# Expert weights staged one matrix at a time between token blocks, and cast on VectorE alone

## The diff under test

`wstage` casts the whole matrix on VectorE; GpSimd casts no weights any more, and the waits on its semaphore are gone. The calls are spread: after block 0 of expert `e` its own down matrix is staged, after block 2 the gate matrix of expert `e + 1`, after block 3 its up matrix; none after block 1. `D0` is staged between the down-projections of the last two steps rather than behind both.

```diff
--- before.py
+++ after.py
@@ -257,7 +257,6 @@
 
             CAST_T = {}
             cast_last = [0]
-            cast_last_v = [0]
 
             def wstage(m, retire_tkt, src=None, kind=None, slot=None):
                 nonlocal n_sx
@@ -266,35 +265,23 @@
                     slot = m % 5
                 nch, wch = (8, 512) if kind == "gu" else (4, 1024)
                 if cast_last[0]:
-                    SY.wait(sgp, cast_last[0])
-                    SY.wait(sv, cast_last_v[0])
+                    SY.wait(sv, cast_last[0])
                 else:
                     SY.wait(sv, PHASE_A_V)
                 SY.op("dma_start",
                       out=xt_buf[:, :].rearrange("p (c t) -> p c t", c=nch),
                       in_=src).inc(sx, 16)
                 n_sx += 1
-                G.wait(sx, 16 * n_sx)
-                if retire_tkt:
-                    G.wait(spe, retire_tkt)
-                for c in range(nch // 2):
-                    kk = G.op("tensor_copy",
-                              warena[:, slot * 4096 + c * wch:
-                                     slot * 4096 + (c + 1) * wch],
-                              xt_buf[:, c * wch:(c + 1) * wch])
-                gt = kk.inc(sgp, 1)
                 V.wait(sx, 16 * n_sx)
                 if retire_tkt:
                     V.wait(spe, retire_tkt)
-                for c in range(nch // 2, nch):
+                for c in range(nch):
                     kk = V.op("tensor_copy",
                               warena[:, slot * 4096 + c * wch:
                                      slot * 4096 + (c + 1) * wch],
                               xt_buf[:, c * wch:(c + 1) * wch])
-                vt = kk.inc(sv, 1)
-                CAST_T[m] = (gt, vt)
-                cast_last[0] = gt
-                cast_last_v[0] = vt
+                CAST_T[m] = kk.inc(sv, 1)
+                cast_last[0] = CAST_T[m]
 
             XNT_RDY = [0] * 5
             XT_FREE = [0] * 5
@@ -554,8 +541,7 @@
                     if m < 4:
                         T.wait(sw[m % 4], 16)
                     else:
-                        T.wait(sgp, CAST_T[m][0])
-                        T.wait(sv, CAST_T[m][1])
+                        T.wait(sv, CAST_T[m])
                 for pr in (2 * half, 2 * half + 1):
                     banks = (4, 5) if pr % 2 == 0 else (6, 7)
                     for bank in banks:
@@ -660,11 +645,16 @@
                     V.drain()
                     prev_inter[k] = V.op("tensor_copy", ibuf[:, :],
                                          t1_sb[:, :]).inc(sv, 1)
-                if tb == 3:
-                    for j in range(3):
-                        m = 3 * (e + 1) + j
-                        if 4 <= m < 3 * (E + 1):
-                            wstage(m, RETIRE.get(m - 5))
+                if tb == 0:
+                    m = 3 * e + 2
+                elif tb == 2:
+                    m = 3 * (e + 1)
+                elif tb == 3:
+                    m = 3 * (e + 1) + 1
+                else:
+                    m = -1
+                if 4 <= m < 3 * (E + 1):
+                    wstage(m, RETIRE.get(m - 5))
 
             for it in range(5):
                 emit_tile(it)
@@ -677,13 +667,12 @@
             emit_tile_post(3)
             for k in range(3, len(steps)):
                 emit_step(k)
+            dsrc = dmat.rearrange("(c p) d -> p c d", p=128)
             down_group(len(steps) - 2, 0)
             down_group(len(steps) - 2, 1)
+            wstage("D0", RETIRE[3 * E - 2], src=dsrc[:, 0:4, :], kind="d", slot=1)
             down_group(len(steps) - 1, 0)
             down_group(len(steps) - 1, 1)
-
-            dsrc = dmat.rearrange("(c p) d -> p c d", p=128)
-            wstage("D0", RETIRE[3 * E - 2], src=dsrc[:, 0:4, :], kind="d", slot=1)
             wstage("D1", RETIRE[3 * E - 1], src=dsrc[:, 4:8, :], kind="d", slot=2)
 
             out_bufs = [out_buf, inter2_sb[:, :].bitcast(F32)]
@@ -701,8 +690,7 @@
                     banks = (4, 5) if pr % 2 == 0 else (6, 7)
                     T.wait(sv, ACC_T[(E, tb, pr)])
                     if tb == 0 and pr == 0:
-                        T.wait(sgp, CAST_T["D1"][0])
-                        T.wait(sv, CAST_T["D1"][1])
+                        T.wait(sv, CAST_T["D1"])
                     for bank in banks:
                         t_wait_bank(bank)
                     for oc in (2 * pr, 2 * pr + 1):
```

## What the kernel has to compute

```python
xn = _layernorm(x)                                    # x: (2, 8192, 1024) f32
u  = xn @ B                                           # B: (1024, 64)
h_t = sigmoid(A_diag) * h_{t-1} + u_t                 # scan over time
s  = hs @ C + xn @ D                                  # D: (1024, 1024)

r = sigmoid(xn @ gate_w + gate_b)                     # 16 experts
vals, idx = top_k(r, 2);  vals = vals / sum(vals)
_mlp(x, wg, wu, wd) = (silu(x @ wg) * (x @ wu)) @ wd  # 1024 -> 512 -> 1024
ffn = xn + _mlp(xn, shared...) + sum_k vals_k * _mlp(xn, experts[idx_k]...)
out = x + s * silu(ffn)
```

## The kernel as it stood

| | before |
|---|---|
| time, median of 3 executions | 2175.22 us (2174.28 to 2178.41) |
| profiled execution: its time / span of its slowest core | 2177.0 us / 2175.2 us |
| spans of the 8 cores | 2155.7 to 2175.2 us |
| mean granted TensorE clock of the cores | 0.892 to 0.898 |
| PE (TensorE matmul) busy | 1627.4 us, 75% of the span |
| DVE (VectorE) busy | 931.9 us, 43% |
| ACT busy | 200.4 us, 9% |
| POOL (GpSimd) busy | 162.2 us, 7% |
| casts into `warena` on POOL | 160, 134.1 us |
| casts into `warena` on DVE | 160, 100.6 us |
| chain of work that ended last | PE 66%, DMA 14%, DVE 9%, POOL 2% |

### Profiler output for the unedited kernel

How to read it: one execution, slowest core, us unless ns; L and a number is a source line. 1 busy time by engine, 2 the same in 40 slices (tenths; PEclk the granted TensorE clock), 3 DMA queues, 4 the chain that set the end, 5 groups by cost and what they waited for, 6 DMA issues and landing times.

```text
span 2175.2 us, 18828 instructions; the slowest of 8 cores (2155.7 to 2175.2 us)
## 1 busy us (share of the span) xinstructions
PE 1627.4 (75%) x7074; PEld 692.9 (32%) x7074; DVE 931.9 (43%) x1822; ACT 200.4 (9%) x355; POOL 162.2 (7%) x192
## 2 busy tenths in 40 slices
PE   0223467969697969696969696969696969787977
PEld 0000123424243424242424242424242424333422
DVE  0477434434343444444434344434444444343532
ACT  0000111101010101010101010101010101000111
POOL 1000000000000010101010101010101010101012
PEclk9956778989898989898989898989898989898989
DMA  9821100111112121213030303030303030303058
GB/s 149 149 77 39 39 1 18 60 53 63 63 55 75 42 78 39 81 36 103 14 116 1 116 1 116 1 116 1 116 1 116 1 116 0 116 2 115 1 86 108
DMA packets 58874, 134.79 MB, mean 62 GB/s; under 512 B 3793, under 2 KB 8018, under 8 KB 57762
## 3 DMA queue, kind: packets, MB, share of 16 engines
q1 hardware_dynamic: 48354, 120.66, 17.6%
q0 software_dynamic: 10432, 12.95, 4.7%
HBM read 129.76 MB, written 16.78 MB: 67 GB/s over the span
## 4 chain that ended last, share of the span: by engine, by line
PE 66%; DMA 14%; DVE 9%; another core or an unknown queue 3%; issue 3%; POOL 2%; DVEq 2%; ACT 1%; POOLq 0%; SPq 0%; ACTq 0%
PE pb L58 66%; DMA xt_buf<-ewu 6%; DMA xt_buf<-ewd 4%; DMA out<-inter_sb 2%; POOL warena L58 2%; DVE warena L58 2%; DVE acc L58 2%; DVEq L70 1%; DVE inter_sb L58 1%; DVE x L58 1%; DVE m_sb L58 0%; DVE xnT L58 0%; DMA xt_buf<-xt 0%; DVE xb L58 0%
## 5 line engine op out<-in xcount | busy, mean ns | idle before, releaser
L58 PE MATMUL pb<-xnT,warena 128*128 128x512 bf16 x4608 | 1066.5, 390 | 252.1 <-POOL warena L58 229.4
L58 PEld LDWEIGHTS pb<-xnT,warena 128*128 128x128 bf16 x4608 | 453.6, 100 | 829.2 <-issue 333.9
L58 PE MATMUL pb<-inter_sb,warena 128*128 128x512 bf16 x2176 | 500.4, 384 | 40.0 <-DVE m_sb L58 39.2
L58 DVE TENSOR_TENSOR t_sb<-silu_sb,pb 128x512 bf16<-128x512 bf16 x272 | 185.2, 685 | 606.1 <-ACT silu_sb L58 606.1
L58 DVE TENSOR_TENSOR acc<-acc,pb 128x512 f32<-128x512 f32 x576 | 368.8, 683 | 127.1 <-PE pb L58 126.7
L58 PEld LDWEIGHTS pb<-inter_sb,warena 128*128 128x128 bf16 x2176 | 213.6, 99 | 307.8 <-issue 61.9
L58 ACT ACTIVATE silu_sb<-pb 128x512 bf16<-128x512 f32 x272 | 162.4, 597 | 1574.8 <-PE pb L58 1574.8
L58 POOL CAST warena<-xt_buf 128x512 bf16<-128x512 f32 (+1 forms) x160 | 134.1, 875 | 1943.3 <-DMA xt_buf<-ewu 1411.5
L58 DVE CAST warena<-xt_buf 128x512 bf16<-128x512 f32 (+1 forms) x160 | 100.6, 686 | 294.8 <-DMA xt_buf<-ewd 153.0
L58 DVE TENSOR_TENSOR inter_sb<-t_sb,m_sb 128x512 bf16<-128x512 bf16 x256 | 91.6, 420 | 5.9
L58 PE MATMUL pb<-xb,onesc 128*1 128x512 bf16 (+1 forms) x40 | 19.4, 486 | 96.5 <-DVE x L58 96.5
(11 more groups left out here) (69 smaller groups left out, 242.3 us busy)
## 6 DMA issues: line engine op xcount, KB each, us to landing
xt_buf<-ewu SPq DMA_DIRECT2D x16, 2048.0 KB
xt_buf<-ewd SPq DMA_DIRECT2D x16, 2048.0 KB
xt_buf<-ewg SPq DMA_DIRECT2D x15, 2048.0 KB
out<-xt SPq DMA_DIRECT2D x1, 8192.0 KB
xt_buf<-xt SPq DMA_DIRECT2D x8, 1024.0 KB, 9.1
out<-inter_sb POOLq DMA_DIRECT2D x16, 512.0 KB, 7.4
xt_buf<-dmat SPq DMA_DIRECT2D x2, 2048.0 KB
xt_buf<-xt SPq DMA_DIRECT2D x2, 512.0 KB, 65.6
```

Source lines behind the costliest of these rows:

```text
L58: return Inst(getattr(self.real, name)(*a, **kw))
```

## A guess before measuring

Where the change acts, TensorE was taken to be bound by the hand-over between experts. Savings of 162, 39, 16 and 7 less 1 made 223 us, 2175 - 223 = 1952; predicted 1950 us, 8 times in 10 between 1922 and 1985.

## Timing with the edit

New time over old: 0.8998, so faster.

| | before | with the change |
|---|---|---|
| time, median of 10 executions | 2178.43 us | 1959.69 us |
| ratio, 95% interval | | 0.8998 (0.8977 to 0.9018) |
| profiled execution: time / span of its slowest core | 2177.0 / 2175.2 us | 1959.06 / 1957.2 us |
| PE busy | 1627.4 us (75%) | 1607.7 us (82%; some matmul records are missing) |
| DVE busy | 931.9 us | 959.2 us |

The change takes 218 us off (0.1002 x 2178). A few executions of either kernel were disturbed by a lower clock on one die; the ratio leaves them out.

What follows compares the result with a forecast made beforehand.

Steps and rivals of the forecast that it cites:

- The first gap: Before the next expert's first matmuls: TensorE's wait for the second matrix falls from 16.2 to 5.4 us, 15 x 10.8 = 162.
- What remains of a hand-over: Between experts: the second matrix's cast stays, eight casts taking 2.84 us, and TensorE waits 5.4 us with one slow restart.
- The second gap: In the next expert's first block: the third matrix's casts ahead of VectorE's evictions cost 39.2 us; 39 us saved.
- Slow restarts: Matmuls after a gap run slower, about 1.7 us each time; about ten after second gaps vanish, saving 16 us.
- The last phase: At the end: the last matrix's 7.81 us transfer now runs under the last down-projections, saving 7 us.
- The casts inside a block: On VectorE within a block: about 2.8 us more of casts, which should end just before TensorE needs the banks.
- The first hand-over: At the first change of expert, where GpSimd had cast its half early: 1 us lost.
- The strongest way to the other side: Casts on VectorE alone at 0.71 us each stall every block: about 2095 us, 2180 with further stalls; slower 0.02.

## Looking back

### Why the prediction was right

The prediction named 1950 us between 1922 and 1985, faster with 0.97; 1959.69 us was measured, a ratio of 0.8998 (0.8977 to 0.9018) to the kernel before.

The main cause is the schedule of the staging calls. In the kernel before, all three matrices of the next expert went through one staging buffer after the last block, so TensorE stood 16.3 us at each of 15 hand-overs from one expert to the next (245.2 us) for the second one's transfer and casts, and 39.2 us more in the first blocks, where VectorE's copy of the mask, which frees a bank that TensorE needs, stood behind the third one's casts. Spreading the calls over the blocks left 5.6 us at each of the 15 (83.5 us) and nothing of the 39.2. With the spread calls but the casts split between GpSimd and VectorE as before, the whole gain was there and 14 us more (ratio 0.8932). With VectorE casting alone but the calls as before, the kernel was slightly slower than before (ratio 1.0051, 1.0034 to 1.0069).

The prediction had two gaps at a hand-over, the wait before the next expert's first matmuls and the one before the down-projections of its first block, and after each gap a slow restart, matmuls at a lower clock. Point by point, from the first hand-over's restart on (374.94 us in the trace before, 383.91 after) to the last down-projections (2063.51 and 1855.82), 1688.6 us became 1471.9, 216.7 less, where the sum had 162 + 39 + 16 = 217:

- *The first gap, 15 x 10.8 = 162 us.* The waits of the 15 hand-overs fell from 245.2 to 83.5 us (88.3 less 4.8 of the first), 161.7. The prediction took its 15 waits of 16.2 us from the row of waits that ended with a GpSimd cast. That row holds only 14 hand-overs and the 13.9 us for the last matrix, whose transfer the sum counts once more; the fifteenth hand-over, 15.8 us, stood in the row of VectorE's casts. The two slips cancel, and that is luck. What remains of a hand-over was forecast from four casts of 1.42 us with GpSimd idle; eight took 2.76, and TensorE waited 5.5 us, not 5.4. With the gate matrix's call put back beside the up matrix's, the long wait was back (17.4 us) and the kernel took 2138.35 us, 179 more.
- *The second gap, 39 us.* It is gone: the down-projections follow the first 32 matmuls without idle time. With the down matrix's call put back after the last block, 36.6 us of such waits were back and the kernel took 2007.11 us, 47 more.
- *Slow restarts, 16 us.* What remains of the 216.7 is 15.8 us. The size fits better than the count: about ten of the second gaps were to be followed by slow matmuls, and only 5 of the 16 were (16 down-projections in 5.0 to 6.4 us, 9.1 us above the 3.61 of the others). The rest of the 15.8 is not traced to single restarts. One restart per hand-over is left and costs 2.0 us, not 1.7: with the gate and up calls one block earlier no wait was left at the hand-overs, 32 matmuls took 7.08 instead of 9.06 us, and the kernel took 1841.18 us.
- *The last phase, 7 us.* From the last down-projections to the first product with `D`, 24.4 us became 18.0, so 6.4. The forecast put the whole transfer of `D1` under matmuls. It started only at 1863.30, behind `D0`'s casts, and 5.61 us of wait remain; the casts also delayed evictions by 1.90 us.
- *The casts inside a block.* They were to end just before TensorE needs the banks, and did: with eight casts ahead of it, the copy that frees the bank ended at 915.01 us and the down-projections began at 915.98. In the expert loop no other wait appeared.
- *The first hand-over, 1 us lost.* It waited 4.79 instead of 3.45 us.

The difference of 8 us between the sum's 1952 and the measured 1959.7 lies mostly outside the change. The kernel before was itself 3 us slower on the second occasion (2178.43 against 2175.22), and in the profiled cores the first phase was 7.6 us longer (8.97 less the 1.34 of the first hand-over). Its longest wait, on work that the change does not touch, was 81.2 us against 73.8; among the eight cores it spread from 70.0 to 78.4 in the kernel before and from 70.6 to 81.2 with the change, and no run tells why. The output phase was 3.9 us shorter. So 9.0 - 216.7 - 6.4 - 3.9 = -218.0, the difference of the two spans.

The strongest way to the other side, slow VectorE casts stalling every block, did not occur: VectorE's casts took 0.35 us each in a row when GpSimd was idle. (It was priced for 51 matrices; 49 are staged, 47 of the experts and 2 of `D`.)

### What to carry to other kernels

A wait is put down to what came last, but its price is the whole chain ahead of it: here GpSimd's casts ended the waits, but 8.7 of the 16.1 us of the hand-over looked at were a transfer that could start only when the one staging buffer was free, and VectorE casting in GpSimd's place gained nothing. A row of waits by releaser is no count of one kind of place either: look at what each wait stands before. Count from the last point where the engine was busy, and place each load so that its transfer and its conversion both end a stage before the use. The change left eight casts at the hand-over; with those calls one block earlier too, the kernel took 1841.18 us, another 120 less. The price of a call's place in an in-order engine's queue is paid by whatever stands behind it, even if nobody needs its data for long. Moving the work to the engine that is at that moment on the path (eight casts instead of four on VectorE at each hand-over) costs time: with the spread calls, leaving half of them on GpSimd was 14 us faster.

### What the runs showed of the hardware

VectorE and GpSimd slowed each other when they cast at once. VectorE alone did four casts of 128x512 in 1.42 us in the kernel before, and GpSimd alone, with the calls spread, in 2.29 us. Side by side, in the timeline of the kernel before:
```profile
1116.47 2.67 DVE L58 CAST warena<-xt_buf 128x512 bf16<-128x512 f32 x4 [8.70 <-DMA xt_buf<-ewu]
1116.57 3.05 POOL L58 CAST warena<-xt_buf 128x512 bf16<-128x512 f32 x4 [77.78 <-DMA xt_buf<-ewu]
```
Side by side eight casts took 3.15 us (1116.47 to 1119.62); VectorE alone does eight in 2.76. The Trainium skill, "GPSIMD Engine Reference", "Key points", says that GpSimd shares its SBUF interfaces with VectorE, with contention when VectorE is in a two-port mode or reads two SBUF inputs. The trace agrees as to the contention, with 2.67 against 1.42 us; in which mode these casts run, no run here shows. In this kernel GpSimd's half of a cast paid only when it ran at another time than VectorE's.

TensorE's granted clock fell to half (the 1.2 of its 1.2 and 2.4 GHz) while it stood idle for 5.5 us at a hand-over: 0.74 on average over the idle time, 0.53 in the 4.3 us behind it. About ten matmuls in those 4.3 us took some 0.43 us each instead of 0.22, which comes to 2.0 us per restart. The Trainium skill, "TensorE: Matmul & The Clock Gate", "What's actually happening", says that the throttled state is the default and that activity releases it; the trace agrees, with 0.53 granted in the 4.3 us after the restart and 1.00 in the 3.9 us behind them.
